# Delta-rule attention layer: gram mask dropped, lanes transposed, projections moved up one turn

## The diff under test

`blockmask` and the four GpSimd multiplications of the grams by it are gone; `copy_g` copies only the blocks under the diagonal instead (two copies for one). `lanemask` and the VectorE multiplication by it are gone; GpSimd clears the part of the lanes on and above the diagonal with one `affine_select`, which VectorE waits for. The lanes stay transposed through the 60 steps; the last product writes the transposed inverse, and ScalarE makes the plain one from it (VectorE made the copy before). The fills of queries and keys 0 to 8 and the two exponentials of decay rows are prepared two turns ahead, in chunk 3, and once more ahead of the loop; grams, values and the lanes stand earlier in the turn; the terms of the next chunk's inverse have the same places in all four chunks. Each projected block keeps its first tap on ScalarE and three on VectorE. The diff, cut:

```diff
-    RING = [("dec",), ("e", 0), ("e", 1)] + [("p",) + f for f in CONV[:12]] \
-        + [("gram", c, s) for c in range(NCH) for s in range(2)] + [("p",) + f for f in CONV[12:]]
+    FILLS = [("p",) + f for f in CONV]
+    GRAM = [("gram", c, s) for c in range(NCH) for s in range(2)]
+    RING = FILLS[0:9] + [("e", 0), ("e", 1), ("dec",)] + FILLS[9:13] + GRAM[0:2] + FILLS[13:14] + GRAM[2:4] \
+        + FILLS[14:15] + GRAM[4:8] + FILLS[15:21]
     NF = len(RING)
-    V0 = 23
+    E0, DEC, V0 = 9, 11, 15
...
-        ly = ysq[0:R].rearrange("p (i c) -> p i c", c=C)
-        lyt = lanes[:].rearrange("p (c i) -> p i c", i=C)
+        ly = ysq[0:R].rearrange("p (c i) -> p c i", i=C)
...
             def inverses(q):
-                sp.wait_ge(seq["lane"], now(q, NLANE - 1, NLANE))
+                sp.wait_ge(seq["lane"], now(q, NLANE, NLANE))
                 sp.sem_inc(carrier, 1)
+                sp.dma_start(dt_dram, dtl).then_inc(seq["d_out"], 16)
+                sp.wait_ge(seq["dl_done"], now(q))
                 sp.dma_start(d_dram, lanes[:]).then_inc(seq["d_out"], 16)
-                sp.wait_ge(seq["lane"], now(q, NLANE, NLANE))
-                sp.dma_start(dt_dram, dtl).then_inc(seq["d_out"], 16)
                 sp.wait_ge(seq["d_out"], now(q, 32, 32))
...
-            def off_blocks(q, z, c):
-                if c == 0:
-                    pool.wait_ge(seq["at_out"], now(q, 48, 48))
-                a = at[z][0:R, c]
-                pool.tensor_tensor(a, a, blockmask[:].unsqueeze(1).broadcast_to([R, H, R]), ALU.mult).then_inc(seq["mask_done"], 1)
+            def strict_part(q):
+
+                pool.wait_ge(seq["lane"], now(q, 1, NLANE))
+                pool.sem_inc(carrier, 1)
+                pool.affine_select(out=lanes[:], in_=lanes[:], compare_op=ALU.is_ge, fill=0.0, base=-1, pattern=[[-1, C], [1, C]],
+                                   channel_multiplier=0).then_inc(seq["strict"], 1)
 
...
                     decayed_state(n + 1, z, 1)
-                    pool.wait_ge(seq["fill"], now(q1, 3, NF))
+                    pool.wait_ge(seq["fill"], now(q1, E0 + 2, NF))
                     decay_rows(z, b + 1)
                     normalized(n + 1, z, 1)
+                    strict_part(q1)
+                    key_lengths(q1)
                     decayed_state(n + 2, z, 2)
-                    off_blocks(q1, 1 - z, 0)
-                    key_lengths(q1)
                     normalized(n + 2, z, 2)
                     decayed_state(n + 3, z, 3)
-                    for c in range(1, NCH):
-                        off_blocks(q1, 1 - z, c)
                     normalized(n + 3, z, 3)
 
...
             def copy_g(s, n):
                 act.wait_ge(S["g_psum"][s], now(n))
-                act.activation(half(gs, s)[0:R], bank[6 + s][0:R, 0:GH * R].rearrange("p (h j) -> p h j", j=R), ACT.Copy).then_inc(S["g_copied"][s], 1)
+                g = bank[6 + s][:, 0:GH * R].rearrange("p (h j) -> p h j", j=R)
+                act.activation(half(gs, s)[C:2 * C, :, 0:C], g[C:2 * C, :, 0:C], ACT.Copy)
+                act.activation(half(gs, s)[2 * C:R, :, 0:2 * C], g[2 * C:R, :, 0:2 * C], ACT.Copy).then_inc(S["g_copied"][s], 1)
+
+            def inverse_lanes(q):
+                act.wait_ge(seq["lane"], now(q, NLANE, NLANE))
+                act.activation(lanes[:].rearrange("p (i c) -> p i c", c=C), dtl.rearrange("p (c i) -> p i c", i=C), ACT.Copy).then_inc(seq["dl_done"], 1)
...
                 def decayed_queries(n, z, c):
@@ -1026,45 +1031,62 @@
                     q1, z1 = b * 2 + (z + 1), 1 - z
                     for c in range(NCH):
                         n = q * NCH + c
+                        q2 = q + 2
                         decayed_queries(n, z, c)
                         if c == 0:
+                            exponentials(DEC, q1, z1)
                             gates(q, 0)
-                        if c < 3:
-                            for s in range(2):
-                                copy_g(s, n + 1)
+                        if c == 3:
+                            inverse_lanes(q1)
+                            first_tap(0, q2, z)
+                        for s in range(2):
+                            copy_g(s, n + 1)
                         if c == 0:
-                            prepare_keys(q1, z1, 0, 4)
-                        if c == 1:
-                            prepare_keys(q1, z1, 11, 13)
-                        if c == 2:
-                            prepare_values(q1, z1, 23, 24)
+                            first_tap(12, q1, z1)
+                            silu(2, q1, z1)
                         if c == 3:
-                            prepare_values(q1, z1, 29, 30)
+                            first_tap(1, q2, z)
+                            silu(6, q1, z1)
                         copy_w(n)
                         if c == 0:
                             gates(q, 1)
-                            prepare_keys(q1, z1, 4, 6)
+                            for i in (13, 14, 15):
+                                first_tap(i, q1, z1)
+                            silu(3, q1, z1)
                         if c == 1:
-                            prepare_keys(q1, z1, 13, 15)
+                            for i in (26, 27, 28):
+                                first_tap(i, q1, z1)
                         if c == 2:
-                            prepare_values(q1, z1, 24, 26)
+                            for s in range(2):
+                                act.wait_ge(S["vt_psum"][s], now(n + 1))
+                            silu(4, q1, z1)
+                            first_tap(29, q1, z1)
+                            silu(5, q1, z1)
+                            first_tap(30, q1, z1)
                         if c == 3:
-                            prepare_values(q1, z1, 30, 31)
+                            first_tap(2, q2, z)
+                            first_tap(3, q2, z)
+                            silu(0, q2, z)
+                            first_tap(4, q2, z)
                         mean_squares(n)
                         if c == 0:
-                            prepare_keys(q1, z1, 6, 8)
+                            first_tap(18, q1, z1)
                         if c == 2:
-                            prepare_values(q1, z1, 26, 27)
+                            first_tap(31, q1, z1)
                         if c == 3:
-                            for s in range(2):
-                                copy_g(s, n + 1)
-                            prepare_values(q1, z1, 31, 32)
+                            squares(q2, z)
+                            first_tap(5, q2, z)
+                            first_tap(6, q2, z)
+                            silu(1, q2, z)
                         for s in range(2):
                             natural_keys(s, n + 1, z if c < 3 else z1, (c + 1) % NCH)
                         if c == 0:
-                            prepare_keys(q1, z1, 8, 11)
-                        if c == 2:
-                            prepare_values(q1, z1, 27, 29)
+                            first_tap(21, q1, z1)
+                        if c == 3:
+                            first_tap(7, q2, z)
+                            first_tap(8, q2, z)
+                            for i in (E0, E0 + 1):
+                                exponentials(i, q2, z)
...
                 dve.wait_ge(seq["fill"], now(q, V0 + 1, NF))
-                dve.tensor_tensor(ly, lyt, bp[:].unsqueeze(2).broadcast_to([R, C, C]), ALU.mult).then_inc(seq["lane"], 1)
-                dve.wait_ge(seq["lane"], now(q, 4, NLANE))
-                dve.tensor_tensor(ly, ly, lanemask[:], ALU.mult).then_inc(seq["lane"], 1)
+                dve.wait_ge(seq["strict"], now(q))
+                dve.tensor_tensor(ly, lanes[:].rearrange("p (c i) -> p c i", i=C), bp[:].unsqueeze(1).broadcast_to([R, C, C]), ALU.mult).then_inc(seq["lane"], 1)
 
             def lane_op(k, q):
+
                 j = k // 2 + 1
-                t = tmp[:, 0:(C - 1 - j) * j].rearrange("p (i c) -> p i c", c=j)
-                low = ly[:, j + 1:C, 0:j]
+                t = tmp[:, 0:(C - 1 - j) * j].rearrange("p (c i) -> p c i", c=j)
+                a = ly[:, 0:j, j + 1:C]
                 dve.wait_ge(seq["lane"], now(q, LANE0 + k, NLANE))
                 if k % 2 == 0:
-                    dve.tensor_tensor(t, ly[:, j + 1:C, j:j + 1].broadcast_to([R, C - 1 - j, j]),
-                                      ly[:, j:j + 1, 0:j].broadcast_to([R, C - 1 - j, j]), ALU.mult).then_inc(seq["lane"], 1)
+                    dve.tensor_tensor(t, ly[:, 0:j, j:j + 1].broadcast_to([R, j, C - 1 - j]),
+                                      ly[:, j:j + 1, j + 1:C].broadcast_to([R, j, C - 1 - j]), ALU.mult).then_inc(seq["lane"], 1)
                 else:
-                    dve.tensor_tensor(low, low, t, ALU.add).then_inc(seq["lane"], 1)
-
-            def lane_finish(q, z):
```

(284 more changed lines are left out.)

61 lines of the change are left out of this document (30 added, 31 removed).

## The computation

```python
q = _short_conv(x @ Wq, conv_q).reshape(b, t, h, d)
k = _short_conv(x @ Wk, conv_k).reshape(b, t, nh, h, d).transpose(0, 1, 3, 2, 4)   # nh = 3
v = _short_conv(x @ Wv, conv_v).reshape(b, t, nh, h, dv).transpose(0, 1, 3, 2, 4)
# _short_conv: 4 taps over time, then silu
beta = 2.0 * jax.nn.sigmoid(x @ Wb)...
g = -jnp.exp(A_log) * jax.nn.softplus(x @ Wa + dt_bias)
q = _l2norm(q) * d ** (-0.5)
k = _l2norm(k)
def step(S, inp):
    qt, kt, vt, bt, gt = inp
    S = S * jnp.exp(gt)[..., None, None]
    for i in range(nh):
        ki, vi, bi = (kt[:, :, i], vt[:, :, i], bt[:, :, i])
        kS = jnp.einsum('bhd,bhde->bhe', ki, S)
        S = S + bi[..., None, None] * (ki[..., None] * (vi - kS)[:, :, None, :])
    o = jnp.einsum('bhd,bhde->bhe', qt, S)
    return (S, o)
# then rms norm of o, times silu(gate), @ Wo
```

## Where the time went without the edit

| stretch of the span, us | what runs | PE busy | DVE busy | ACT busy | POOL busy | PE clock |
|---|---|---|---|---|---|---|
| 0 to 1296 | first layer, decay and beta inputs | 976.73 | 398.90 | 278.41 | 3.83 | 0.73 |
| 1296 to 1538 | delta layer: constants, first turn's preparation, start of the loop | 116.58 | 131.41 | 67.49 | 53.72 | 0.64 |
| 1538 to 6028 | delta layer, the turns | 3099.64 | 3413.29 | 1712.87 | 931.84 | 0.82 |
| 6028 to 6566 | experts | 483.58 | 104.48 | 196.04 | 0.00 | 0.95 |

### Its profile

One profiled execution on the slowest core, in us unless ns is written; L12 is line 12 of the kernel. 1 busy time (PEld: TensorE's weight loads), 2 busy tenths in 40 slices (PEclk: granted clock), 3 DMA queues, 4 the chain that ended last, 5 costly groups with the idle time before them and its releaser, 6 DMA issues. The chain is left out here.

```text
span 6565.7 us, 104349 instructions
## 1 busy us (share of the span) xinstructions
PE 4676.5 (71%) x33090; PEld 3889.5 (59%) x33090; DVE 4048.1 (62%) x12366; ACT 2254.8 (34%) x6417; POOL 989.4 (15%) x943
## 2 busy tenths in 40 slices
PE   7777777637776677676667776667777667776898
PEld 4555555436665566666566666566666556665666
DVE  2333333157777777777777777877777777775211
ACT  2222222224333334433333433333433333443333
POOL 0000000022122121222221212212212212111000
PEclk7677777658888788888788888788888778888999
DMA  0000000010010000000010001010001001001000
GB/s 6 8 5 5 5 5 5 21 44 19 17 22 17 21 20 20 18 20 19 17 24 19 19 17 22 17 24 19 19 17 22 17 22 21 19 18 42 14 10 11
DMA packets 377339, 115.69 MB, mean 18 GB/s; under 512 B 333873, under 2 KB 365498, under 8 KB 376162
## 3 DMA queue, kind: packets, MB, share of 16 engines
q1 hardware_dynamic: 376810, 109.32, 7.5%
HBM read 61.24 MB, written 48.01 MB: 17 GB/s over the span
## 5 line engine op out<-in xcount | busy, mean ns | idle before, releaser
L1083 DVE SCALAR_TENSOR_TENSOR l_y<-l_bank,l_cw,l_y 128x128 f32<-128x128 f32 x5544 | 1574.2, 342 | 696.1 <-ACT l_y L937 696.1
L1338 PE MATMUL l_bank<-l_xb,l_wp 128*128 128x131 f32 x3696 | 728.2, 351 | 777.0 <-DVE l_y L1083 777.0
L1338 PEld LDWEIGHTS l_bank<-l_xb,l_wp 128*128 128x128 f32 x3696 | 619.4, 248 | 881.4 <-DVE l_y L1083 844.7
L937 ACT ACTIVATE l_y<-l_bank,l_cw 128x128 f32<-128x128 f32 x1848 | 540.5, 368 | 608.8 <-PE l_bank L1338 604.7
L341 DVE TENSOR_REDUCE l_mx<-l_bank 128x2 f32<-128x384 f32 (+1 forms) x192 | 115.5, 601 | 621.4 <-PE l_bank L409 621.4
L881 POOL TENSOR_TENSOR l_mse<-l_ms,l_qeps 128x2 f32<-128x2 f32 x128 | 24.9, 194 | 3080.7 <-ACT l_bank L1017 3080.7
L1416 PE MATMUL l_bank<-l_nrhs,l_nt 128*96 128x128 f32 x2048 | 305.6, 313 | 192.8 <-DVE l_nrhs L1198 192.8
L1129 DVE TENSOR_TENSOR l_ysq<-l_ysq,l_tmp 96x30 f32<-96x30 f32 (+14 forms) x990 | 430.9, 435 | 14.4
L1126 DVE TENSOR_TENSOR l_tmp<-l_ysq 96x30 f32<-96x30 f32 (+14 forms) x990 | 398.0, 402 | 8.9
L1416 PEld LDWEIGHTS l_bank<-l_nrhs,l_nt 128*96 128x96 f32 x2048 | 284.6, 194 | 199.4 <-DVE l_nrhs L1198 199.3
L1358 PE MATMUL l_bank<-l_dt,l_gs 128*96 128x96 f32 x2064 | 225.6, 268 | 184.4 <-DVE l_vn L1161 143.6
(11 more groups left out here) (241 smaller groups left out, 9045.5 us busy)
## 6 DMA issues: line engine op xcount, KB each, us to landing
diag_dram<-l_at SPq DMA_DIRECT2D x99, 128.0 KB, 3.1
l_lanes<-diag_dram SPq DMA_DIRECT2D x33, 384.0 KB, 3.2
dinv_dram<-l_lanes SPq DMA_DIRECT2D x33, 384.0 KB, 3.0
dinv_t_dram<-l_exd SPq DMA_DIRECT2D x33, 384.0 KB, 3.2
l_dd<-dinv_dram SPq DMA_DIRECT2D x390, 32.0 KB, 1.9
l_dt<-dinv_t_dram SPq DMA_DIRECT2D x390, 32.0 KB, 1.9
l_wp<-in_w_proj SPq DMA_DIRECT2D x1, 4096.0 KB
moe_w<-in_w_t SPq DMA_DIRECT2D x2, 2048.0 KB
```

The lines of the kernel that those rows point to most:

```text
L937: ins = act.activation(y[g % 2][:, k0 + k, :], bank[i % 2][:, k * XW + HALO:(k + 1) * XW], ACT.Copy, scale=cw[:, g * H + k0 + k, TAPS - 1: ...
L1083: ins = dve.scalar_tensor_tensor(out=a, in0=bank[i % 2][:, k * XW + HALO - shift:(k + 1) * XW - shift], scalar=cw[:, blk, TAPS - 1 - shift ...
L1338: ins = pe.matmul(out[:, k * XW:(k + 1) * XW], wp[:, blk * P:(blk + 1) * P], xb[z][:], start=True, stop=True)
```

## A guess before measuring

VectorE's list was taken to set the pace, 140.4 us a turn. Net 6 us of work plus 8 us of waits saved, 14 us times 32, gives 450 us: 6552 - 450 + 30 is about 6130 us, range 5990 to 6320.

## Measured

Change in run time: +5.4%.

The changed kernel takes 6909.35 us, the median of four runs (6897.02 to 6917.15), against 6554.57 us before (6544.96 to 6569.54). The ratio is 1.0537, with a 95% interval of 1.0512 to 1.0563: slower by 355 us.

A forecast was written before the change was run, and what follows sets the result against it.

The forecast's parts named there:

- Savings on VectorE: Each turn: lanemask product 1.22 us, copy of the inverse 1.03 us, slowed lane steps; 8 us less, net 6 us.
- a wait on GpSimd's select: Added to VectorE each turn, since GpSimd first finishes a normalization: estimated at 2 us.
- slowed steps: Lane steps beside GpSimd's blockmask multiplications, 1.71 against 0.36 us: about 6 us a turn, most to go with the mask.
- The chain through DRAM: Chunk 3: TensorE needs the loaded inverse before going on, leaving VectorE about 8 us short of work.
- I expect the waits together to fall by 8 us: Each turn, from the new order: shorter chunk 0 wait and earlier values, against the gap in chunk 3.
- the wait of up to 8.3 us: Chunk 0, no longer beginning with exponentials and three fills of queries: its wait of up to 8.3 us should shrink.
- The way to the other side: Chunk 3, 72 VectorE taps and most silus behind the inverse's round trip: both engines stall over 20 us a turn, near 6600.
- The preparation ahead of the loop: Before the turns: grows by nine fills and their taps, about 30 us.

## Review

### Why the prediction was wrong

The prediction was 6130 us, with faster by over 0.2% at 0.89; the kernel became 355 us slower (6909 us). It expected VectorE to lose 6 us of work and wait in each of 32 turns, the new order to shorten the waits by another 8 us, and the start of the loop to grow by 30 us.

**The main cause.** A turn has four chunks, 0 to 3. The new order puts the products of the next turn's first chunk that use the inverse of the diagonal blocks (the block products) at the beginning of chunk 3, right behind the small VectorE steps, the lanes, that make this inverse. Before they can run, the inverse goes through a ScalarE copy, a store to DRAM and a load back. TensorE takes its list in order, so its next projections and the update of the running chunk stand behind that wait: 268.3 us in the 27 waits from 2000 to 6000 us, 9.9 us each. Two runs show it from both sides. With only this wait taken away (the loads fetched the inverse of the turn before, everything else in its place) the changed kernel took 6577 instead of 6909 us, 332 us less. With only this one move (the block products and ScalarE's copies behind them) added to a kernel with the old order, that kernel went from 6381 to 6694 us, 313 us more.

**Savings on VectorE: right.** The prediction took 8 us of work from VectorE in a turn, gave 2 back for a wait on GpSimd's select, and so expected 6 net, 190 us in 32 turns. With the masks and lanes changed and the order left alone the kernel took 6381 us, 174 us or 5.4 us a turn less than before. That the sum came out so near is in part luck, since two terms were off in opposite directions. The busy time fell by 6.3 us instead of 8: the lane steps went from 25.0 to 20.9 us a turn, 4.1 us where the prediction put nearly 6 down to the multiplications by `blockmask`. Some of the slowed steps that it counted start at 3116.2 to 3118.0 us, when none of these multiplications runs (the next three start at 3118.83), and such steps are still slowed, beside GpSimd's decay of the state (1.10 instead of 0.36 us). And the idle time grew by only 0.9 us instead of 2. In the changed kernel the wait for the select is 2.07 us in the turn looked at, as estimated.

**The chain through DRAM: seen, and its gap rightly sized.** The prediction named ScalarE's copy, a store, a load, block products and the copy behind them, and gave VectorE about 8 us without work. The gap is 9.5 us.

**The step that failed: "I expect the waits together to fall by 8 us".** With a gap of 8 us in chunk 3 counted against it, this takes gains of some 16 us a turn in other places for granted, for which the only row given was the wait of up to 8.3 us. They did not come. With the wait for the inverse taken away, the new order was not 16 us a turn faster than the old one but 5.3 us slower (141.5 against 136.2 us, masks and lanes changed in both). The gap itself was only a little too small in the sum: taking the wait away gave 332 us, or 10.4 us a turn, instead of 8. In VectorE's idle time it reads so: with the 2 us for the select, a fall of 6 us a turn was forecast, and it rose by 14.7, from 33.5 to 48.2. That is 20.7 us a turn or some 660 us of the 779 us between forecast and measurement. Most of the rest, some 110 us, is VectorE's busy time, which fell by 4.6 us a turn in the changed kernel (108.1 to 103.5) and not by 8.

- Chunk 0 was to lose much of its wait of up to 8.3 us for first taps. This wait shrank only from 8.27 to 6.25 us, and the idle time of the chunk went from 12.0 to 12.7 us in the turns looked at. Just ahead of the chunk the residual itself now waits 5.32 us in every second turn and about 2.5 in the others (0.4 and 2.9 in two turns before). On TensorE the matmuls of the two exponentials now stand between the output projection and the state products that this residual needs; before, the projection alone stood there.
- The wait of 8 us stands at the head of everything in chunk 3: update, terms of the inverse, taps. It cannot be set against gains elsewhere in the turn, since the old order had filled that time with work that did not need the inverse. In the kernel before, the wait for it cost TensorE 8.8 us in 4000 us.
- Behind the gap, chunk 3 has more idle time on VectorE: 3.4 us for the second product, 3.8 and 1.8 us for first taps, 2.4 us for the output projection. VectorE works off 3.97 us of taps before the term that TensorE waits 5 us for.

**The way to the other side: the right place, half of the cause, too small a time.** The strongest way to a slower kernel was given as chunk 3 with 72 taps and most silus crowded behind the round trip of the inverse, stalling by over 20 us a turn, near 6600 us. VectorE does idle for 25 us in chunk 3 (8.8 before), but the kernel took 6909 us. But with the block products moved behind the update and the state products, and all 72 taps left in the chunk, the kernel took 6655 us, 255 us less than the changed one. So the wait at the head is the larger part of the loss, and not the crowd behind it. Slower by over 0.2% had been given a chance of 0.08.

**The preparation ahead of the loop: about right.** 30 us were expected; the first residual starts 37.7 us later than in the kernel that has the masks and lanes changed and the old order (1487.0 against 1449.3 us). Against the kernel before (1468.6 us) it is only 18.4 us, since the mask changes alone bring it forward by 19.3 us, which the prediction did not count.

**What stays open.** Of the 528 us that the new order costs, 332 belong to the wait and 38 to the start. The remaining 158 us, some 5 us a turn, were read from the trace only. With the wait taken away the turn still has 141.5 us against 136.2 in the old order, VectorE is busy for 1.5 us more of it (103.3 against 101.8) and idle for 3.7 us more (38.1 against 34.4). The two waits at the turn's end, for the output projection (2.3 us against 1.2) and for the first residual (3.9 against about 1.5), are together 3.5 us longer. Most of the busy time is that of lane steps which now meet GpSimd's decay of the state twice a turn instead of once: they come to 22.4 us a turn in the changed kernel, against 20.9. No run moved the exponentials or the lanes away from there, so these two readings are not shown by experiment.

### What to carry to other kernels

When work is moved forward in lists that are taken in order, ask for every moved instruction when its last input arrives, and what stands behind it in the same list; the wait is paid by all of that, on every engine that feeds from it. An irregular order, one that treats one chunk otherwise than its neighbours, can be the trace of such a late input: making all chunks alike took the cover away. Estimate such a change by its stalls alone, and book gains elsewhere only if a row shows what will fill the time; and split a change of several parts before judging it, since here one part won 174 us and the other lost 528.

### What the runs showed of the hardware

**Around a stall TensorE is at its lower clock, and the work behind it runs slower.** In chunk 3 of the changed kernel TensorE's mean granted clock was 0.66. The windows of TensorE (stretch, length, busy us and count, granted clock, DMA share, GB/s) show where:

```profile
3093.00:3102.00 9.00, 0.50 (x16) 0.80 0.00 1
3104.00:3114.00 10.00, 0.20 (x1) 0.50 0.41 102
3114.00:3117.00 3.00, 3.00 (x19) 0.50 0.37 57
3126.00:3134.00 8.00, 7.37 (x83) 1.00 0.00 0
3142.20:3153.20 11.00, 5.22 (x27) 0.67 0.00 0
3290.20:3301.20 11.00, 5.22 (x24) 0.62 0.02 3
```

The clock had already fallen in the quiet stretch before 3102, beside the lanes, to 0.50, the lower of its two levels (1.2 of 2.4 GHz). It stayed there through the wait for the inverse, and the 16 block products behind it took 2.88 us; 16 such products took 1.52 us at 3312.4, at a clock of 1.00. The ends of two turns show the same groups at the half clock and at the full one:

```profile
3301.19 3.73 PE L1351 MATMUL l_bank<-l_gr,l_later 64*96 64x512 f32 x4
3304.85 3.73 PE L1430 MATMUL l_bank<-l_st,l_kq 128*96 128x128 f32 x16
...
3153.17 1.95 PE L1351 MATMUL l_bank<-l_gr,l_later 64*96 64x512 f32 x4
3155.05 1.99 PE L1430 MATMUL l_bank<-l_st,l_kq 128*96 128x128 f32 x16
```

The two groups take 7.4 us instead of 3.9, and the residual's waits of 5.32 and 0.58 us instead of one of 2.46 are this difference. In the 11 us before them TensorE had been busy for 5.22 us in both turns, and yet its clock had come back by 3153 in the one and stayed at 0.50 until 3308.5 in the other; why, no run shows. The mean clock of the span agrees: 0.796 in the changed kernel and in the old order with the early block products, 0.821 with the wait taken away, 0.816 in the old order with the masks and lanes changed. The Trainium skill, in "TensorE: Matmul & The Clock Gate" (Part 1), says that the half clock is the default and activity releases it. These rows agree in kind: 0.50 through 10 us with 0.20 us of work, and 1.00 from 3126 on.

**Two-input VectorE work on SBUF slows beside some of GpSimd's.** The lane steps (two SBUF inputs) of 210 elements take 0.36 us alone and up to 1.71 us beside GpSimd's multiplications, while the taps, which read one of their inputs from PSUM, stay at 0.34 us throughout. Beside GpSimd's power of the key lengths (5.42 us) the lane steps keep their price: one of 96x130 took 0.29 us beside it, at 3065.3, and 0.28 without it, at 3099.3. The Trainium skill, in "GPSIMD Engine Reference" (Key points), states that GpSimd shares its SBUF interfaces with VectorE and names instructions with two SBUF inputs; the rows on the multiplications agree.

**One product has two prices, and its cause was not found.** The 96x1024 product that opens the lanes takes 1.22 us in the old order with the masks and lanes changed and 1.92 us in the changed kernel (medians of 33 each), beside the same power on GpSimd. The first of the 33 in the changed kernel took 1.22 us too, so its shape and its operands alone are not the cause. The first pair of lines is the usual one of the changed kernel, the second its first one, the last three are of the old order with the masks and lanes changed:

```profile
3060.59 5.42 POOL L849 TENSOR_TENSOR l_nl<-l_sse,l_root 96x32 f32<-96x32 f32 x1
3060.65 1.92 DVE L1139 TENSOR_TENSOR l_ysq<-l_lanes,l_bp 96x1024 f32<-96x1024 f32 x1 [2.07 <-POOL l_lanes L855]
...
1410.36 5.44 POOL L849 TENSOR_TENSOR l_nl<-l_sse,l_root 96x32 f32<-96x32 f32 x1
1410.52 1.22 DVE L1139 TENSOR_TENSOR l_ysq<-l_lanes,l_bp 96x1024 f32<-96x1024 f32 x1
...
3157.39 1.27 POOL L853 TENSOR_SCALAR_AFFINE_SELECT l_lanes<-l_lanes 96x1024 f32<-96x1024 f32 x1 [17.68 <-DVE l_sse L1107]
3157.74 0.94 DVE L1112 SCALAR_TENSOR_TENSOR l_bp<-l_bl,l_inv 96x32 f32<-96x32 f32 x1
3158.90 1.22 DVE L1116 TENSOR_TENSOR l_ysq<-l_lanes,l_bp 96x1024 f32<-96x1024 f32 x1 [0.21 <-DVE l_bp L1112]
```

Where the product is cheap, it starts 0.16 to 0.27 us after the power, and the small product in front of it had met the select and took 0.94 or 1.04 us instead of 0.19. Where it is dear, VectorE had waited for the select and the product starts 0.06 us after the power. So the 0.7 us is hardly a loss of the new order: the two products together are busy for 2.1 to 2.3 us either way. No run took this apart.
